# Graph attention on one core: 24 instead of 28 of a chunk's 64 edge columns picked by TensorE, 40 instead of 36 gathered by GpSimd

### What is the reference?

```python
h = (x_flat @ W_gat).reshape(M, HEADS, NUM_EXPERTS)      # 4 heads, 4 experts
a_src = (h * att_src).sum(-1)
a_dst = (h * att_dst).sum(-1)
e = jax.nn.leaky_relu(a_src[src] + a_dst[dst], negative_slope=0.2)
e_max = jax.ops.segment_max(e, dst, num_segments=M)
ee = jnp.exp(e - e_max[dst])
denom = jax.ops.segment_sum(ee, dst, num_segments=M)
alpha = ee / (denom[dst] + 1e-16)
msg = h[src] * alpha[:, :, None]
agg = jax.ops.segment_sum(msg, dst, num_segments=M).reshape(M, HEADS * NUM_EXPERTS) + b_gat
```

### What was edited?

One constant is changed, and with it all that hangs on it:

```diff
--- before
+++ after
@@ -2072,7 +2072,7 @@
 NEAR = 4
 FAR = TILES // NEAR
 PICK_COLS = 4
-PICKS = 7
+PICKS = 6
 TURNED = PICKS * PICK_COLS
 ASKED = RUN - TURNED
 ST = HD * (EX + 2)
```

### What did one profiled run look like?

The page is one execution under the profiler, slowest core; times in us unless marked ns, Lnnn a source line. Parts: engine busy times, 40 slices in busy tenths (PEclk is TensorE's granted clock), DMA queues, the critical chain, the costliest instruction groups (busy, mean ns, idle before and its releaser), DMA issues. The chain is left out here.

```text
span 11463.4 us, 161281 instructions
## 1 busy us (share of the span) xinstructions
PE 9103.5 (79%) x63012; PEld 5610.1 (49%) x63012; DVE 7259.3 (63%) x9519; ACT 4544.6 (40%) x10517; POOL 5444.8 (47%) x5545
## 2 busy tenths in 40 slices
PE   4999899899994598579788888876475489998956
PEld 3666566566652465332222222232333377777742
DVE  5778787700000699434799999963544477888863
ACT  2333333343441233223588778742232133333322
POOL 0002777777777000057555555554072277666630
PEclk7999899999997799679999999986586599999977
DMA  5000100100110000000000000000000132222220
GB/s 179 19 20 21 32 21 22 33 22 23 37 32 1 27 20 5 26 12 1 1 2 2 2 2 2 2 1 1 0 1 1 12 58 55 54 54 54 54 60 8
DMA packets 274313, 281.61 MB, mean 25 GB/s; under 512 B 203177, under 2 KB 227509, under 8 KB 267768
## 3 DMA queue, kind: packets, MB, share of 16 engines
q1 hardware_dynamic: 96280, 251.62, 6.7%
q0 software_dynamic: 177312, 20.11, 3.1%
HBM read 210.29 MB, written 61.06 MB: 24 GB/s over the span
## 5 line engine op out<-in xcount | busy, mean ns | idle before, releaser
L2107 POOL DMA_INDIRECT sorted<-by_row_rows,by_row_idx x2112 | 2054.8, 973 | 2888.4 <-SPq L62 1178.1
L2193 POOL DMA_INDIRECT sorted<-r_rows,r_pos x2112 | 2055.3, 973 | 1706.8 <-PE bank L597 1064.9
L1773 DVE TENSOR_TENSOR a_top<-bank,a_k 128x2048 f32<-128x2048 f32 x896 | 1972.4, 2278 | 7.8 <-ACT a_qs L1828 6.9
L2488 PE MATMUL bank<-g_tab,g_hot 128*128 128x256 f32 x7392 | 1679.3, 391 | 230.9 <-DVE g_hot L2528 129.9
L2488 PEld LDWEIGHTS bank<-g_tab,g_hot 128*128 128x128 f32 x7392 | 1447.6, 197 | 462.3 <-DVE g_hot L2528 198.7
L2472 POOL DMA_INDIRECT g_g<-table,g_el x1188 | 1188.7, 1001 | 572.7 <-issue 355.1
L578 PE MATMUL bank<-f_space,f_proj 128*128 128x512 f32 x2048 | 982.3, 603 | 379.7 <-DVE f_qa L780 377.3
L1975 PE MATMUL bank<-a_top,sc_pick_row 128*32 128x512 f32 x7168 | 952.4, 615 | 306.6 <-DVE a_top L1773 290.9
L2182 DVE TENSOR_TENSOR_SCAN r_work<-r_hit,r_base 128x528 f32<-128x528 bf16 x772 | 1017.1, 1317 | 27.6
L1821 ACT ACTIVATE a_over<-a_k,a_qs 128x64 f32<-128x64 f32 x4096 | 1021.4, 337 | 0.0
L780 DVE TENSOR_TENSOR f_qa<-f_qa,bank 128x512 f32<-128x512 f32 x128 | 82.2, 684 | 1473.2 <-PE bank L587 1279.2
(11 more groups left out here) (509 smaller groups left out, 13664.6 us busy)
## 6 DMA issues: line engine op xcount, KB each, us to landing
f_wm<-folded SPq DMA_DIRECT2D x16, 4608.0 KB
g_near<-near SPq DMA_DIRECT2D x231, 256.0 KB
sorted<-r_rows,r_pos POOLq DMA_INDIRECT x2112
sorted<-by_row_rows,by_row_idx POOLq DMA_INDIRECT x2112, 2.1
states<-g_st SPq DMA_DIRECT2D x33, 768.0 KB, 3.8
g_g<-table,g_el POOLq DMA_INDIRECT x1188
fp_raw<-t_modes SPq DMA_DIRECT2D x4, 2304.0 KB, 15.8
folded<-fp_turned SPq DMA_DIRECT2D x16, 576.0 KB, 9.1
```

The lines of the kernel that those rows point to most:

```text
L1773: v.tensor_tensor(top[:, n % RD].rearrange("p q (h s) -> p q h s", s=S), q, kk, ALU.max).then_inc(top_done, 1)
L2107: p.indirect_dma_start(out=self.dst, out_offset=bass.IndirectOffsetOnAxis(ap=self.idx[:, k:k + 1], axis=0), in_=self.rows[:, k, :], in_off ...
L2193: p.indirect_dma_start(out=self.dst, out_offset=bass.IndirectOffsetOnAxis(ap=self.pos[:, k // PART_STEPS, at:at + 1], axis=0), in_=self.ro ...
L2488: last = pe.matmul(out, hot[:, n % HB, k, j * P:(j + 1) * P], by_near[:, k, :, 0:HD * EX], start=(k == 0), stop=(k == NEAR - 1))
```

### What were the times without the change?

| what | value |
|---|---|
| median of 3 runs | 11465.66 us |
| the profiled execution | 11465.24 us |
| its span | 11463.4 us |
| busy share of the span: PE, DVE, ACT, POOL | 79%, 63%, 40%, 47% |
| first to last gather of the stage (L2472) | 9180.4 to 10940.6 us |
| first to last matmul of the stage (L2488) | 9184.3 to 11038.3 us |

### What was expected?

The PE and DVE loop bound the stage at 56.39 us a chunk; POOL would take over. Last gather at 10894.6 us, plus 2.3 and 15.5, ends the stage at 10912.4, 147.8 us less: 11318 us, range 11280 to 11345.

### What happened to the run time?

The edit saved 1.3% of the run time.

| kernel | median us | lowest to highest | ratio to before, 95% interval |
|---|---|---|---|
| before | 11462.40 (4 runs) | 11455.63 to 11473.07 | |
| changed | 11315.37 (4 runs) | 11311.06 to 11326.01 | 0.9872, 0.9855 to 0.9889 |

The change makes the kernel 147 us faster, 1.3%. The forecast was 11318 us, in a range of 11280 to 11345 us, worked out from three runs of before with a median of 11465.66 us.

A forecast was written before the change was run, and what follows sets the result against it.

The forecast's parts named there:

- The loop: PE and DVE's cycle per chunk: 56.39 us less 6.91 for a pick and 0.4 for smaller DVE instructions, 49.1 us.
- POOL becomes the bound: In the stage, 40 gathers take 52.0 us a chunk, above the loop's 49.1 us; POOL is never held back.
- The pace: POOL's time per gather, taken from its 360 gathers before it was first held back: 1.2996 us.
- both bounds, 1.248 and 1.312 us: Time per gather: 1.248 us where DVE does nothing that matters, 1.312 us in a chunk where POOL was held back.
- The landing and the tail: Stage end: the last gather lands 2.3 us after it begins; L2571 to the end of L2603 takes 15.5 us.
- The new wait: DVE idles about 3 us per chunk at `gathered`, ahead of L2571, at no cost beyond POOL's pace.
- The pauses: PE pauses twice per chunk: about 6 us before the fourth pick, about 3 us before the third.
- The clock: PE restarts at half clock after pauses; a restart costs 1.75 us, giving a loop of 50.9 us, still under 52.0 us.
- a sign of being wrong: In the stage, PE's granted clock staying low for more than about 4 us after a pause.
- Rival 4: PE stays at half clock through whole picks: 68.1 us a chunk, 375 us more, 11840 us; chance 0.02.
- Rival 1, the lock: Each DVE compare of L2528 holds up gathers for its whole run: 55.9 us a chunk, 11447 us; chance 0.02.
- Rivals 2, 3 and 5: POOL slower, 11384 us, chance 0.06; PE and DVE stay bound, 11224 us, 0.03; change doesn't work, 11466 us, 0.01.

The follow-up runs named there:

- e1: Changed kernel with the last 10 of each chunk's 40 gathers left out, so it computes something else: 11238.97 us, 0.9803 of before.
- e2: Changed kernel with one pick fewer still, 5 picks and 44 gathers per chunk: 11470.29 us, 1.0011 of before.
- e3: Changed kernel with one-hot matrices made three picks ahead in four buffers, not two ahead in three: 11319.15 us, 0.9876 of before.
- e7: Changed kernel with 6 extra DVE products (128x512, two SBUF inputs) per chunk ahead of the gather wait: 11346.84 us, 0.9897 of before.
- e9: Changed kernel with 2 extra DVE compares of 128x2048 per chunk ahead of the gather wait: 11370.84 us, 0.9921 of before.
- e6: Changed kernel with 8 extra DVE compares of 128x512 per chunk ahead of the gather wait: 11313.11 us, 0.9870 of before.

### Why was the prediction right, point by point?

- **The loop.** "56.39 - 6.91 - 0.4 = 49.1 us": with ten gathers a chunk out of the way it is 49.38 us (e1). The five smaller instructions take 0.56 us in place of 0.62 us.
- **POOL becomes the bound.** It never waits; e1 moves the bound back to the loop, e2 moves the time by the gathers alone, e3 shows that freeing the loop gives nothing.
- **The pace.** I took 1.2996 us; it was 1.2966 us. Over 1319 gathers that is 4 us, the whole difference between the 147.8 us that I summed up and the 151.7 us that the stage lost. The changed kernel has 12 compares a chunk beside 40 gathers, where the one before had 14 beside 43 or so; both bounds, 1.248 and 1.312 us, held for all kernels but e7 and e9, which put longer work beside the gathers.
- **The luck.** That the whole kernel lost 147.0 us where I had summed up 147.8 us is closer than the method can be: the stage alone lost 4 us more, and outside it the start of the stage and what follows it move by more than that from trace to trace. By the profiled execution alone the forecast was 9 us too low (11317.4 against 11326.01 us).
- **The landing and the tail.** 2.3 us and 15.5 us were taken; from the last gather's start at 10895.62 to L2571 at 10898.18 it is 2.6 us, and L2571 to the end of L2603 is 15.5 us.
- **The new wait.** I expected DVE to idle about 3 us a chunk, it idles 4.8 us. That was a slip of meaning: I had set the spare time of the loop, 2.9 us (measured, 2.4), equal to DVE's idle time. It changes no term of the sum.
- **The pauses.** There are two per chunk, as forecast, but their sizes are the other way round: 5.9 us ahead of the third pick, where I had about 3 us, and 2.4 us ahead of the fourth, where I had 6 us. I had let the third pick start with DVE's half of its matrix, 7.4 us after L2571; it starts after 9.2 us, with ACT's half, and ends late by the half clock as well. This doesn't touch the sum.
- **The clock.** The half clock stands behind the longer pause alone; behind the pause of 2.4 us the window shows 1.00. It lasts into the third pick, which takes up to 10.16 us, 3 us more than 7.14, so "1.75 us" for a restart was too low here. The earlier trace rows could have told me, with 29 of a pick's 32 matmuls in 9.06 us. In the pick of 10.16 us the clock is low for about 6 us, longer than the 4 us that I had named as a sign of being wrong; the sign came, and the forecast was right all the same. It costs nothing, because that pick's result isn't needed before the running sums are done, and POOL waits for none of it. Rival 4 is out: no pick behind it runs at half. The Trainium skill (TensorE: Matmul & The Clock Gate, "Part 1: The HAM clock gate") says that idling throttles the array and activity releases it; the windows agree, and the price stays in one pick.
- **Rival 1, the lock.** As I priced it, with each compare of L2528 holding POOL for its whole 0.499 us, it is out: eight more of them cost nothing (e6). But the delay is there, and e9 shows it. The Trainium skill (SBUF — State Buffer, "Who interferes with whom") calls it an exclusive lock of a shared port pair; the traces agree in so far as each side is seen to wait for the other, gathers for compares of 1.29 us (e9) and compares of 0.49 us for gathers (e6). That a compare of 0.49 us delays no gather doesn't come out of such a lock alone, and stays open.
- **Rivals 2, 3 and 5** are out by the pace, by the bound and by the counts of 1320 gathers and 6336 matmul rows.

### What carries over to other kernels?

When two paths share a stage by a split of the work, price each path alone, per unit moved: here a pick of four columns is worth 6.91 us to one loop and 4 x 1.30 = 5.2 us to the other queue, and the time is the larger of two lines that cross. First ask whether the slower path is busy or only waiting: one more buffer made the seven-pick version 2.2% faster, more than moving the split did, since it removed pauses in place of work. And an engine's idle time at its new wait isn't the slack of the loop it belongs to; leaving out the work of the bound shows the slack.

### What did the runs show of the hardware that I had not expected?

- The delay of an indirect gather by VectorE doesn't follow VectorE's busy time. Among compares the length of the single instruction decides: 8 of 0.49 us, none; 2 of 1.29 us over the same number of elements, 1.67 us a chunk. The kind decides too: a reduction of 1.22 us, none. The stage behind, in the kernel before, shows the far end of it. Timeline of DVE and POOL:

```profile
11086.75 2.35 DVE L2731 TENSOR_SCALAR k_pick<-k_x,k_low 128x4096 f32<-128x4096 f32 x1 [14.22 <-ACT k_x L2683]
11087.30 2.63 POOL L2654 DMA_INDIRECT k_se<-states,k_end  x1 [0.30 <-issue]
11089.14 4.48 DVE L2732 SCALAR_TENSOR_TENSOR k_pick<-k_x,k_low,k_pick 128x4096 f32<-128x4096 f32 x1
11090.23 4.22 POOL L2654 DMA_INDIRECT k_se<-states,k_end  x1 [0.30 <-issue]
```

  Both gathers end 0.8 us after the DVE instruction that ran when they began, as does the second one of e9 above. The Trainium skill (DMA: Bandwidth & Descriptors, "SWDGE vs HWDGE vs iDMA") gives a reason: descriptors of a DMA issued from GpSimd are written by GpSimd into rings in SBUF, through what VectorE locks. No run here looks into that.
- The wait goes both ways: short compares beside gathers were lengthened from 0.49 us to as much as 0.70 us, while the gathers kept their 0.94 us (e6).
- Why some gathers beside a pair of L2528 compares are 0.2 us longer, when those beside the linked compares of e6 (0.04 us apart) are not, stays open. The pair runs without a gap, 0.88 us in all, which would fit; compares without a gap weren't tried by themselves.
